# First mixing blocks by register-addressed transfers, and weight quantisation between the row statistics

## The edit

The four weight matrices are loaded through ScalarE's queue instead of SyncE's. The 16 mixing blocks of group 0 no longer go through `mix_d`: 16 ids are loaded into one row of SBUF, from there into registers of SyncE, and 16 transfers of one 32 x 32 block each (4 KB) go from the table to the diagonals; VectorE zeroes that buffer. The other groups keep their way, with one write of all tiles to `mix_d`. On VectorE the three weight passes move into the first iteration: scaling and the first clip behind the moments of group 0, the last clip behind the largest value, and the causal mask (`see`) behind the rounding. On GpSimd the word of the blank rows and the packing masks move behind the zeroing of `kx[1]`. On TensorE 12 idle matmuls behind the absolute sum go, and 20 instead of 16 stand ahead of the weights' transposes, not behind them.

```diff
@@ -97,6 +97,7 @@
 
     vx = sb("vx", [P, TG * BT, SLOTS, SLOTS * VW])
     ids = sb("ids", [P, 2], i32)
+    first_ids = sb("first_ids", [P, TG * BT], i32)
     bd1 = [sb(f"bd1_{i}", [P, TG, BT, SEQ]) for i in range(2)]
     bd2 = [sb(f"bd2_{i}", [P, TG, BT, SEQ]) for i in range(2)]
     w_nat = X[:, 16:24, :].rearrange("p (w o) d -> p w o d", w=4)
@@ -223,6 +224,7 @@
         return bank[7] if t % 2 and t >= SINGLE else bank[4]
 
 
+    first_ids_in, bd0_ok, bd1_first = sem("first_ids_in"), sem("bd0_ok"), sem("bd1_first")
     ids_in, w_in, rw_in = sem("ids_in"), sem("w_in"), sem("rw_in")
     mix_got, mix_put, bd1_in, bd2_in = [[sem(f"{n}{i}") for i in range(m)] for n, m in (("mix_got", 2), ("mix_put", 3), ("bd1_in", 2), ("bd2_in", 2))]
     x_in = [sem("x_in0"), sem("x_in1")]
@@ -283,10 +285,9 @@
 
         @block.sync
         def _(sp):
+            sp.dma_start(first_ids[0:1, :], sub[0:TG * BT].unsqueeze(0)).then_inc(first_ids_in, 16)
             sp.dma_start(ids[:, 0:1], sub.unsqueeze(1)).then_inc(ids_in, 16)
             sp.dma_start(ids[:, 1:2], cond.unsqueeze(1)).then_inc(ids_in, 16)
-            for i, w in enumerate((wq, wk, wv, wp)):
-                sp.dma_start(w_nat[:, i], w.rearrange("(o p) d -> p o d", p=P)).then_inc(w_in, 16)
 
             def load_x(g):
                 sp.dma_start(X[:, g * TG:(g + 1) * TG, :], x_v[:, g * TG:(g + 1) * TG, :]).then_inc(x_in[g % 2], 16)
@@ -326,13 +327,18 @@
                 sp.dma_start(mix_d[i][t0 * BT:t1 * BT, :], mix_rows[i][t0 * BT:t1 * BT, :]).then_inc(mix_put[part], 16)
 
             load_x(0)
+            block_ids = [sp.alloc_register(f"block{m}") for m in range(TG * BT)]
+            sp.wait_ge(first_ids_in, 16)
+            sp.load(block_ids, first_ids[0:1, :])
+            block_ids = [sp.snap(r, donate=True, min_val=0, max_val=w_mix1.shape[0] - 1) for r in block_ids]
+            sp.wait_ge(bd0_ok, 1)
+            for m, r in enumerate(block_ids):
+                t, b = m // BT, m % BT
+                sp.dma_start(bd1[0][b * SEQ:(b + 1) * SEQ, t, b, :], w_mix1[bass.ds(r, 1), :, :].rearrange("o c d -> (o c) d")).then_inc(bd1_first, 16)
+            load_x(1)
             sp.wait_ge(mix_got[0], 16)
-            put_mix(0, 0, TG, 0)
-            put_mix(0, TG, TILES, 1)
+            put_mix(0, 0, TILES, 1)
             sp.wait_ge(bdz_ok, 1)
-            sp.wait_ge(mix_put[0], 16)
-            load_bd1(0)
-            load_x(1)
             sp.wait_ge(mix_put[1], 16)
             load_bd1(1)
             sp.wait_ge(mix_got[1], 16)
@@ -460,9 +466,7 @@
 
             pool.wait_ge(ids_in, 32)
             get_mix(0)
-            for i in range(2):
-                last = g_.memset(bd1[i][:, :, :, :], 0.0)
-            last.then_inc(bdz_ok, 1)
+            g_.memset(bd1[1][:, :, :, :], 0.0).then_inc(bdz_ok, 1)
             g_.memset(v_sb[:, :, :, :], 1.0)
             for i in range(2):
                 last = g_.memset(bd2[i][:, :, :, :], 0.0)
@@ -482,12 +486,13 @@
             for i in range(2):
                 g_.iota(hrow[:, i, :, :, D], [[TOPK * P, TG], [1, TOPK]], base=(i - 2) * TOPK * GT, channel_multiplier=TOPK, allow_small_or_imprecise_dtypes=True)
             get_mix(1)
-            pool.drain()
-            g_.memset(blank[:, D:D + 1], float(Y_ROWS)).then_inc(blank_ok, 1)
-
-            for i in range(PACK):
-                g_.affine_select(out=packing[:, :], in_=packing[:, :], compare_op=ALU.not_equal, fill=float(E ** i), base=-i, pattern=[[-PACK, LATE_WORDS]], channel_multiplier=1)
+            def blank_and_packing():
+
                 pool.drain()
+                g_.memset(blank[:, D:D + 1], float(Y_ROWS)).then_inc(blank_ok, 1)
+                for i in range(PACK):
+                    g_.affine_select(out=packing[:, :], in_=packing[:, :], compare_op=ALU.not_equal, fill=float(E ** i), base=-i, pattern=[[-PACK, LATE_WORDS]], channel_multiplier=1)
+                    pool.drain()
 
             def zero_kx1():
 
@@ -554,6 +559,7 @@
                 scatter(it - 4, 0, 1)
                 if it == 0:
                     zero_kx1()
+                    blank_and_packing()
                 sub_max(it - 1, 0)
                 rstd_o(it - 2)
                 number(it - 3)
@@ -582,6 +588,8 @@
         def _(act):
             a_ = nc.scalar
 
+            for i, w in enumerate((wq, wk, wv, wp)):
+                act.dma_start(w_nat[:, i], w.rearrange("(o p) d -> p o d", p=P)).then_inc(w_in, 16)
             a_.memzero(kx[0][:, :, :, :]).then_inc(zero0_ok, 1)
 
             a_.memzero(vx[:, :, :, :]).then_inc(vxz_ok, 1)
@@ -829,6 +837,7 @@
             v = nc.vector
 
 
+            v.memset(bd1[0][:, :, :, :], 0.0).then_inc(bd0_ok, 1)
             dve.wait_ge(w_in, 64)
             v.tensor_reduce(wabs[:, :], w_nat[:, :, :, :], AX.XY, ALU.add, apply_absolute_value=True).then_inc(wabs_ok, 1)
             dve.wait_ge(am_sum, 1)
@@ -840,12 +849,18 @@
             v.tensor_scalar(am_neg[:, :], am[:, :], -1.0, None, ALU.mult)
             dve.drain()
             v.tensor_scalar(c_qk[:, :], c_qk[:, :], HD ** -0.5, None, ALU.mult)
-            for i in range(4):
-                v.tensor_scalar(w_z[:, i], w_nat[:, i], am_inv[:, i:i + 1], MAGIC, ALU.mult, ALU.add)
-            dve.drain()
-            v.tensor_scalar(w_z[:, :, :, :], w_z[:, :, :, :], MAGIC, 1.0, ALU.subtract, ALU.min)
-            dve.drain()
-            v.tensor_scalar(w_q[:, :, :, :], w_z[:, :, :, :], -1.0, None, ALU.max).then_inc(am_ok, 1)
+
+            def weights_scaled():
+
+                for i in range(4):
+                    v.tensor_scalar(w_z[:, i], w_nat[:, i], am_inv[:, i:i + 1], MAGIC, ALU.mult, ALU.add)
+                dve.drain()
+                v.tensor_scalar(w_z[:, :, :, :], w_z[:, :, :, :], MAGIC, 1.0, ALU.subtract, ALU.min)
+
+            def weights_clipped():
+
+                dve.drain()
+                v.tensor_scalar(w_q[:, :, :, :], w_z[:, :, :, :], -1.0, None, ALU.max).then_inc(am_ok, 1)
 
             def stats1(g, n):
                 if absent(g):
@@ -1091,7 +1106,7 @@
                 norm_o(it - 2, 2)
                 moments_x(it)
                 if it == 0:
-                    see()
+                    weights_scaled()
                 stats_o(it - 2, 2)
                 norm_o(it - 2, 3)
                 stats_o(it - 2, 3)
@@ -1099,8 +1114,12 @@
                 if it == GROUPS:
                     early_ends()
                 largest_x(it)
+                if it == 0:
+                    weights_clipped()
                 step_x(it)
                 round_x(it)
+                if it == 0:
+                    see()
                 row_max(it - 1, 0)
                 rivals(it - 3)
                 route(it - 3)
@@ -1237,7 +1256,6 @@
             keep_busy(12)
             pe.wait_ge(wabs_ok, 1)
             t_.matmul(bank[0][:, 0:4], ones[:, :], wabs[:, :], start=True, stop=True).then_inc(am_sum, 1)
-            keep_busy(12)
 
             def transpose_w():
                 pe.wait_ge(am_ok, 1)
@@ -1252,7 +1270,10 @@
                 if absent(g):
                     return
                 if n == 0:
-                    pe.wait_ge(bd1_in[g % 2], 16 * BT * (g // 2 + 1))
+                    if g == 0:
+                        pe.wait_ge(bd1_first, 16 * TG * BT)
+                    else:
+                        pe.wait_ge(bd1_in[g % 2], 16 * BT * (g // 2 + g % 2))
                     pe.wait_ge(x_in[g % 2], 16 * (g // 2 + 1))
                     wait(pe, q_copied, g, 2, 2, lag=1)
                 else:
@@ -1460,8 +1481,8 @@
                 mix2_T(it - 3, 0)
                 mix1(it, 1)
                 if it == 0:
+                    keep_busy(20)
                     transpose_w()
-                    keep_busy(16)
                 if it == 1:
                     keep_busy(8)
                 attend(it - 2, 2)
```

## What the kernel has to compute

```python
def bitlinear(x, w):                      # wq, wk, wv, wp: 256 x 256
    n = (x - mean(x)) / sqrt(var(x) + EPS)
    s = 127 / clip(max(abs(n)), 1e-5)     # one scale a row
    am = mean(abs(w))                     # one scale a matrix
    return (round(n * s) / s) @ (clip(round(w / (am + EPS)), -1, 1) * am).T

y = einsum('bct,bcd->bdt', x, w_mix1[sub])      # the first mixing
q, k, v = bitlinear(y, wq), bitlinear(y, wk), bitlinear(y, wv)
x = x + bitlinear(causal_attention(q, k, v, heads=16), wp)
h = einsum('bct,bcd->bdt', x, w_mix2[cond])     # the second mixing
x = x + top2_of_16_experts(h, w_router, w_gate, w_up, w_down)
```

## The kernel as it stood

| | before |
|---|---|
| median of 3 runs | 405.96 us |
| lowest, highest | 403.38, 406.71 us |
| the profiled execution: time | 402.4 us |
| its span in the trace | 400.4 us |
| mean granted TensorE clock | 0.929 |
| busy PE, DVE, ACT, POOL | 78%, 63%, 62%, 53% |
| first mixing matmul (L1262) starts | 18.24 us |
| granted TensorE clock, 0 to 18.24 us | 0.94 |
| granted TensorE clock, 18.24 to 23.00 us | 0.51 |
| granted TensorE clock, 23.00 to 40.00 us | 1.00 |

### One profiled run, no edit

The page is one execution under the profiler, slowest core; times in us unless marked ns, Lnnn a source line. Parts: engine busy times, 40 slices in busy tenths (PEclk is TensorE's granted clock), DMA queues, the critical chain, the costliest instruction groups (busy, mean ns, idle before and its releaser), DMA issues. The chain is left out here.

```text
span 400.4 us, 10262 instructions
## 1 busy us (share of the span) xinstructions
PE 313.3 (78%) x3273; PEld 233.3 (58%) x3288; DVE 253.2 (63%) x892; ACT 247.0 (62%) x586; POOL 212.7 (53%) x260
## 2 busy tenths in 40 slices
PE   5486898989899898989866684999999999991000
PEld 1253464856566485756645463887888888870000
DVE  1553578799998999899787644443444444441865
ACT  9244578789797878979765753465666666650000
POOL 7336234133375765847471567777777666662000
PEclk9889999999999999999989898799999999996555
DMA  6534655844757657472798873566666666613999
GB/s 208 170 116 95 135 120 104 191 83 100 169 137 190 162 133 159 122 184 57 193 233 225 211 228 106 171 193 183 192 177 168 167 171 172 174 37 128 379 399 353
DMA packets 79204, 69.03 MB, mean 172 GB/s; under 512 B 41258, under 2 KB 68399, under 8 KB 79152
## 3 DMA queue, kind: packets, MB, share of 16 engines
q1 hardware_dynamic: 67456, 46.01, 46.8%
q0 software_dynamic: 7152, 17.91, 12.5%
q10 hardware_dynamic: 4544, 4.46, 3.3%
HBM read 35.36 MB, written 30.75 MB: 165 GB/s over the span
## 5 line engine op out<-in xcount | busy, mean ns | idle before, releaser
L548 POOL DMA_INDIRECT y_d<-arena,di x79 | 76.9, 974 | 30.7 <-issue 27.7
L536 POOL DMA_INDIRECT routed<-hrow,posi x64 | 63.5, 992 | 17.0 <-issue 16.2
L1129 DVE SCALAR_TENSOR_TENSOR kT<-kT,xe,bank 128x96 f32<-128x96 f32 x79 | 24.8, 313 | 65.6 <-ACT kT L782 65.4
L1530 PE MATMUL bank<-arena,qT 128*128 x316 | 66.2, 333 | 0.0
L517 POOL TENSOR_TENSOR sc<-sc,mx 128x512 f32<-128x512 f32 x28 | 29.4, 1051 | 42.8 <-DVE mx L937 42.6
L787 ACT ACTIVATE arena<-bank 128x256 f32<-128x256 f32 x79 | 30.3, 383 | 34.0 <-PE bank L1551 33.8
L1530 PEld LDWEIGHTS bank<-arena,qT 128*128 128x128 f32 x316 | 51.2, 196 | 0.1
L1551 PE MATMUL bank<-arena,sc 96*128 x158 | 51.0, 406 | 0.0
L1351 PE MATMUL bank<-arena,qT 128*32 128x256 f32 x512 | 34.3, 385 | 0.0
L1519 PE MATMUL bank<-ident,xe 128*128 128x128 f32 x158 | 31.5, 281 | 2.4 <-DMA xe<-routed 1.6
L777 ACT ACTIVATE qT<-bank 128x256 f32<-128x256 f32 x79 | 29.9, 379 | 1.0 <-PE bank L1519 0.9
(11 more groups left out here) (197 smaller groups left out, 682.5 us busy)
## 6 DMA issues: line engine op xcount, KB each, us to landing
xe<-routed SPq DMA_DIRECT2D x79, 129.0 KB, 2.5
arena<-y_d SPq DMA_DIRECT2D x16, 512.0 KB, 12.2
v_d<-v_sb SPq DMA_DIRECT2D x8, 544.0 KB, 4.5
vx<-v_d SPq DMA_DIRECT2D x32, 136.0 KB
X<-in_x SPq DMA_DIRECT2D x8, 512.0 KB, 4.0
out_x<-X ACTq DMA_DIRECT2D x16, 256.0 KB, 8.2
arena<-kT SPq DMA_DIRECT2D x60, 64.0 KB
routed<-blank SPq DMA_DIRECT2D x17, 129.0 KB
```

Of the source, the lines that this page charges most:

```text
L536: g_.indirect_dma_start(routed, bass.IndirectOffsetOnAxis(ap=posi[g % 2][:, t, k:k + 1], axis=0), hrow[:, g % 2, t, k, :], None).then_inc( ...
L548: g_.indirect_dma_start(y_d, bass.IndirectOffsetOnAxis(ap=di[:, n:n + 1], axis=0), ye[n], None, bounds_check=Y_ROWS - 1, oob_is_err=False) ...
L1129: v.scalar_tensor_tensor(out=hh[t % 2], in0=sg[t % 2], scalar=xe[t % DEEP][:, D + 1:D + 2], in1=bank_gu[t % 2][:, F:2 * F], op0=ALU.mult, ...
L1530: last = t_.matmul(bank_gu[n][:, 0:2 * F], xeT[n][:, c, :], gu[:, c, bass.ds(expert(k - 1), 1), :].rearrange("p o f -> p (o f)"), start=(c ...
```

## Expected

The prediction took one dependence chain in the first 40 us, with no engine full, as the bound. It summed -2.9 us (earlier matmul) + 3.9 us (weight passes) = +1.0 us and forecast 406.5 us, no change, range 403.0 to 409.0 us.

## Measured

The edit cost 0.83% of the run time.

| | before | after |
|---|---|---|
| median of 20 runs each | 404.80 us | 406.83 us |
| lowest, highest | 401.77, 408.34 | 403.64, 409.45 |
| ratio, 95% interval | | 1.0083 (1.0061 to 1.0106) |
| profiled execution: time, span | 402.4, 400.4 us | 405.31, 403.4 us |
| mean granted TensorE clock | 0.929 | 0.918 |

The kernel became slower by 0.8% (the medians lie 2.0 us apart). Single executions of one kernel lie 1.4 to 1.6% apart in this table, so small differences need many of them.

A forecast was written before the change was run, and what follows sets the result against it.

The forecast's parts named there:

- the first 40 us are one chain: Start of the kernel: no engine is full, one dependence chain runs, and group 0's shift moves the whole pipeline behind it.
- An earlier mixing matmul, by 2.9 us: Group 0's first mixing matmul: blocks skip gather and DRAM, so it starts near 15.3 us instead of 18.24.
- The issue of 0.55 us: Sixteen register-addressed transfers of the blocks: 0.55 us each, about 9 us, then 2.0 us to land.
- The 4.3 us at which the ids should be in registers: Before the block transfers: ids estimated in registers about 4.3 us after the start.
- The strongest way to a slower kernel: Register-addressed issues cost some 1.2 us each: matmul near 26 us, time about 417 us; slower by over 1%: chance 0.09.
- The weight passes cost 3.9 us: VectorE behind group 0's statistics: about 2.1 us bare, second clip 1.23, some 0.6 of ScalarE's weight copies; cost 3.9 us.
- 3.3 of its 3.9: Weight passes on VectorE: scaling and first clip about 2.1 us bare, second clip 1.23 us.
- The moved warm-up matmuls fit into waits: TensorE's moved warm-up matmuls fit into waits; no cost entered in the sum.
- The packing masks: The moved packing masks fit into waits; no cost entered in the sum.
- The sum, +1.0 us and "no change": Whole kernel: -2.9 + 3.9 = +1.0 us, under the 3.3 us between runs; within 1%: chance 0.84.

## Afterwards

### Why the prediction was right, and the cost that it missed

The main cause of the slowdown is that the change put two new costs on VectorE's part of group 0's chain, which together outweigh the earlier start. With both undone and the rest of the change kept, the kernel took 400.41 us, beside 404.75 us of the changed kernel and 401.78 us of the kernel before, timed side by side (ratios to before 0.9976, 0.9930 to 1.0023, and 1.0115, 1.0069 to 1.0161). The first cost is the weight passes between the row statistics: group 1's first mixing matmul started at 33.06 us with them and at 30.06 us without, the mask at the front in both, which is 3.0 us. The second is the causal mask behind the rounding, where GpSimd's 6.93 us memset locks it out: 35.87 us with it there and 33.06 us with the mask moved away, 2.8 us. The start was 4.65 us earlier; -4.65 + 3.0 + 2.8 = +1.15 us, and group 1 was measured at +1.30 us.

These shares are read from single profiles and are good to about 1 us: a second profile of the changed kernel had group 1 at 34.84 us, only 0.27 us later than before; it was 3.2 us late at 56 us all the same, as its first scores ran at the lower level of the clock. Which of the two costs weighs more in time is open. Undoing the passes alone gave a ratio to before of 0.9987 (0.9947 to 1.0026), undoing the mask alone 1.0026 (0.9991 to 1.0062). Moving only the mask in the kernel before gave 1.0004 (0.9964 to 1.0043), so that the lockout alone lengthens the time is not shown. Nor is it shown that the earlier blocks by themselves make the kernel faster: with both costs undone group 1 began 4.5 us earlier than before, and the interval still includes no change.

- **That the first 40 us are one chain whose shift goes through to the end**: right for the pair of profiles before and after. The shift of +3.00 us at 53 us is still +3.01 us at the last additions, though it had grown from +1.30 us at 36 us. In the other seven profiles the shift against before changed by 0.4 to 3.6 us between 53 us and the end, so a shift of 1 us in one profile says little of the time.
- **An earlier mixing matmul, by 2.9 us**: right in mechanism, too small. It was 4.65 us (18.24 to 13.59 us). The issue of 0.55 us was good (0.52 measured). The 4.3 us at which the ids should be in registers was an estimate without a source; the first issue began at 3.99 us. From the last issue's end to the matmul it took 1.28 us instead of 2.0. The start before is itself uncertain by 1 us: it was 17.23 us in the profile of the kernel before with only its mask moved. The strongest way to a slower kernel, issues of 1.2 us, did not happen.
- **The weight passes cost 3.9 us**: right in mechanism, 3.0 us measured. At the rounding 1.8 us of this is seen with the mask at the front (24.38 against 22.58 us), and 2.2 us with the mask late (24.84 against 22.67), where the prediction had 3.3 of its 3.9. It let the passes fill only the 0.81 us that VectorE had waited there. The kernel before had other work, the mask (0.8 us), in the same place, and its removal made the wait longer; the prediction counted the passes in and not the mask out. The remaining 1.2 us stands behind the rounding. Holding the clock up with seven more idle matmuls gave back 0.5 us of it; that ScalarE's copies of the weights make up the rest is argued, not tested.
- **Missed: the mask.** The prediction put its move at nothing and never asked what its new neighbour was. The mask's last instruction took 6.29 us instead of 0.18, ending with the memset, and held the scaling of k, its second projection and group 1 back. With the memset cut into eight pieces and no other change the instruction took 0.32 us in the same place. Moved late in the kernel before, alone, it took 6.29 us there too.
- **"The moved warm-up matmuls fit into waits"**: half right. They delayed nothing, but ended 1.7 us before the weights' transposes, and the granted clock of 26 to 30 us was 0.57 instead of 1.00. The packing masks did fit: GpSimd ran them from 33.1 to 35.7 us, and its next input came at 39.5.
- **The sum, +1.0 us and "no change"**: the time rose by 0.83% (0.61 to 1.06), which is within the 1% and the way the sum pointed, though the rise is clear of the interval and so more than no change. (405.96 + 1.0 is 406.96 us; the 406.5 us of the forecast does not follow from the sum.) That the sum came so close to group 1's +1.30 us was luck. The gain at the start was taken 1.75 us too small and the cost of the passes 0.9 us too large, together 2.65 us, and the missed lockout of 2.8 us stood against that. Another 1.6 us came in the first scores, which ran partly at the lower level of the clock. That part is in both profiles of the changed kernel, but also in that of the kernel with both undone (a set of 1.94 us), so it is not shown to belong to the change.

### What to carry to other kernels

Before an instruction of VectorE is moved, look at what GpSimd runs at the new place: a `tensor_scalar` from SBUF to SBUF, here of 32 elements a partition, waited for the rest of a 6.93 us memset and held back everything behind it. Beside the same memset in eight pieces (7.23 us in all) it took 0.32 us, and beside the whole one a scaling that read PSUM took its usual 0.69 us where no locked-out instruction stood ahead of it. So long memsets can be cut into pieces, or put where VectorE works on PSUM; what the cut was worth in time stayed within the scatter here (ratios to before 1.0068 and 1.0115, with overlapping intervals). And when work is moved from a wait into a chain because an earlier start is expected to fill the wait, check that the wait is gone: here VectorE still had time for the passes, and using it for them as before gave the rounding 2.2 us earlier.

### What the runs showed of the hardware

- The lockout works in the other direction as well. While VectorE ran the weight passes, GpSimd's 128x4 power took 1.77 us, beside 1.04 us as the median of its eight in that trace; with the passes put back in front none of the eight took over 1.05 us. It cost nothing there, as the result was waited for later.
- 16 register-addressed transfers of 4 KB were issued by SyncE in 8.32 us, 0.52 us each, little more than plain ones (four plain reads of 16 KB onto the diagonals took 1.74 us in the kernel before, 0.43 each), and the matmul that waited for them began 1.28 us after.
- Single executions of one kernel scatter. The 29 of the kernel before in the last series took 396.37 to 407.01 us, at mean granted clocks of 0.913 to 0.933. The clock alone does not explain it: the two fastest, 396.37 and 396.60 us, had 0.928 both, and another at 0.928 took 403.26 us.
- About 3 us of idle TensorE stood ahead of the first scores in every profile (2.4 to 3.5 us). The scores then ran at the upper level in two of the nine, the kernel before and the one with the mask at the front, and partly at the lower in the other seven, among them the kernel before with only its mask moved. What decides between them was not found.
